# A long convolution by class transforms: all of its sums on VectorE, real and imaginary parts in one instruction

### Which function is being tuned?

```python
def _L0_attn_ref(u, ...):
    res = depthwise_conv3(u @ w_in.T + b_in)        # three parts: x[0], x[1], v
    h = _hyena_filter(...)                          # one filter for each order
    n_fft = 2 * L
    for n in range(ORDER):                          # ORDER = 2
        v_fft = jnp.fft.rfft(v, n=n_fft, axis=-1)
        h_fft = jnp.fft.rfft(h[n], n=n_fft, axis=-1)
        y = jnp.fft.irfft(v_fft * h_fft, n=n_fft, axis=-1)[..., :L]
        v = y * x[:, n]
    return v.transpose(0, 2, 1) @ w_out.T + b_out
```

### What does the change do?

GpSimd does nothing in the two orders any more. VectorE takes over the even sums, the joins, all pair sums, all of `combine` and all eight updates. The intermediate tiles are laid out so that real and imaginary parts lie beside each other, and most of these operations then cover 1024 elements in one instruction. Only the first class of a pair is copied from PSUM by ScalarE; the pair sums read the second class from PSUM directly. The minus sign of the join goes into one of the products. `start_evens` and the first two `even_sums` of the filters stay on GpSimd. The core of the diff:

```diff
-UPDATES = (4, 6, 2, 0, 1, 3)
-POOL_UPDATES = (5, 7)
+UPDATES = (4, 6, 2, 0, 1, 3, 5, 7)
...
-    cv.W4, cv.PLUS, cv.MINUS, cv.C0, cv.S1, cv.S0, cv.C1 = (SUMS[:, i, :] for i in range(7))
+    cv.PLUS, cv.MINUS, cv.C0, cv.C1, cv.W4, cv.S0, cv.S1 = (SUMS[:, i, :] for i in range(7))
+    cv.bases = (SUMS[:, 0:6:5, :], SUMS[:, 1:7:5, :])
+    cv.turned = (SUMS[:, 2:5:2, :], SUMS[:, 3:5, :])
...
-    pool.tensor_tensor(re, base, c, ALU.add if j < 2 else ALU.subtract).then_inc(cv.evened, 1)
-    pool.tensor_tensor(im, s, cv.W4, ALU.add if j < 2 else ALU.subtract).then_inc(cv.evened, 1)
+    half = 0 if j in (0, 3) else 1
+    eng.tensor_tensor(cv.U(n)[:, 2:4, :], cv.bases[half], cv.turned[half], ALU.add if j < 2 else ALU.subtract).then_inc(cv.evened, 1)
...
-    v.tensor_tensor(one[:, 0, :], two[:, 0, :], cv.ODD[:, 0, :], ALU.add).then_inc(cv.halves, 1)
-    v.tensor_tensor(one[:, 1, :], cv.ODD[:, 1, :], two[:, 1, :], ALU.subtract).then_inc(cv.halves, 1)
-    v.wait_ge(cv.halves, 4 * n + 2)
-    v.tensor_tensor(two[:, 0, :], two[:, 0, :], cv.ODD[:, 0, :], ALU.subtract).then_inc(cv.halves, 1)
-    v.tensor_tensor(two[:, 1, :], cv.ODD[:, 1, :], two[:, 1, :], ALU.add).then_inc(cv.halves, 1)
+    v.wait_ge(cv.evened, n + 1)
+    sums, differences = cv.U(n)[:, 0:2, :], cv.U(n)[:, 2:4, :]
+    v.tensor_tensor(sums, differences, cv.ODD[:, :, :], ALU.add).then_inc(cv.halves, 1)
+    v.wait_ge(cv.halves, 2 * n + 1)
+    v.tensor_tensor(differences, differences, cv.ODD[:, :, :], ALU.subtract).then_inc(cv.halves, 1)
...
                 def inverse(r):
                     for i, c in enumerate(classes(r)):
-                        t.wait_ge(joined, 4 * r + 2 * i + 2)
-                        if r >= 1:
-                            t.wait_ge(held, 4 * r - 2 + 2 * i)
+                        t.wait_ge(joined, 2 * r + i + 1)
+                        if r >= 1 and i == 0:
+                            t.wait_ge(held, 2 * r)
+                        elif r >= 1:
+                            t.wait_ge(sums, 2 * r)
...
                 def hold(r):
-                    for i in range(2):
-                        a.wait_ge(inverses, 2 * r + i + 1)
-                        if r >= 1 and i == 0:
-                            a.wait_ge(sums, 4 * r)
-                        for z in range(2):
-                            a.activation(Z[:, i, z, :], m.PS[:, 4 + 2 * i + z, :], ACT.Identity).then_inc(held, 1)
+                    a.wait_ge(inverses, 2 * r + 1)
+                    if r >= 1:
+                        a.wait_ge(sums, 2 * r)
+                    for z in range(2):
+                        a.activation(Z[:, z, :], m.PS[:, 4 + z, :], ACT.Identity).then_inc(held, 1)
...
-            @block.gpsimd
-            def _(pool):
...
@@ multiply, on VectorE
-                        for to, (vz, hz) in enumerate(((0, 0), (1, 1), (0, 1), (1, 0))):
-                            v.tensor_tensor(T[:, i, to, :].rearrange("p (b n) -> p b n", b=B),
-                                            m.PS[:, 2 * i + vz, :].rearrange("p (b n) -> p b n", b=B),
-                                            h[hz], ALU.mult).then_inc(products, 1)
+                        v.tensor_tensor(both(T[:, i, 0:2, :]), both(m.PS[:, 2 * i:2 * i + 2, :]),
+                                        re.to_broadcast([P, 2 * B, D]), ALU.mult).then_inc(products, 1)
+                        v.scalar_tensor_tensor(one(T[:, i, 2, :]), one(m.PS[:, 2 * i + 1, :]), -1.0, im.to_broadcast([P, B, D]),
+                                               ALU.mult, ALU.mult).then_inc(products, 1)
+                        v.tensor_tensor(one(T[:, i, 3, :]), one(m.PS[:, 2 * i, :]), im.to_broadcast([P, B, D]),
+                                        ALU.mult).then_inc(products, 1)
+                    for i in range(2):
+                        v.wait_ge(products, 6 * r + 3 * i + 3)
+                        v.tensor_tensor(T[:, i, 0:2, :], T[:, i, 0:2, :], T[:, i, 2:4, :], ALU.add).then_inc(joined, 1)
+                def sum_pair(r):
+                    v.wait_ge(held, 2 * (r + 1))
+                    v.wait_ge(inverses, 2 * (r + 1))
+                    if r >= 2:
+                        v.wait_ge(combined, 8 * (r // 2))
+                    for to in range(2):
+                        v.tensor_tensor(Q[:, r % 2, 2 * to:2 * to + 2, :], Z[:, :, :], m.PS[:, 6:8, :], SUM_OPS[to]).then_inc(sums, 1)
...
@@ the order of the work on VectorE
                     mix_evens(v, m, cv, o + 1)
-                    split(v, m, cv, at)
-                    split(v, m, cv, at + 1)
-                    multiply(at - PAIRS)
-                    split(v, m, cv, at + 2)
-                    multiply(at - PAIRS + 1)
-                    split(v, m, cv, at + 3)
-                    multiply(at - PAIRS + 2)
+                    start_evens(v, m, cv, o + 1)
+                    spread(at)
+                    spread(at + 1)
                     r = PAIRS * o
-                    sum_too(r + 1, (0, 1, 2, 3))
-                    combine(v, 2 * o, range(8))
+                    multiply(r)
+                    spread(at + 2)
+                    multiply(r + 1)
+                    spread(at + 3)
+                    sum_pair(r)
+                    multiply(r + 2)
+                    sum_pair(r + 1)
+                    combine(2 * o)
                     multiply(r + 3)
-                    sum_too(r + 2, (1, 3))
+                    sum_pair(r + 2)
                     gather(2 * o)
-                    sum_too(r + 3, (1, 3))
-                    combine(v, 2 * o + 1, range(6))
+                    sum_pair(r + 3)
+                    combine(2 * o + 1)
                     gather(2 * o + 1)
                     update(o)
```

More of the change, by code:

```diff
@@ L376, in convolution_state @@
     SUMS = sb("sums", [P, 11, BANK])
-    cv.W4, cv.PLUS, cv.MINUS, cv.C0, cv.S1, cv.S0, cv.C1 = (SUMS[:, i, :] for i in range(7))
+    cv.PLUS, cv.MINUS, cv.C0, cv.C1, cv.W4, cv.S0, cv.S1 = (SUMS[:, i, :] for i in range(7))
+    cv.bases = (SUMS[:, 0:6:5, :], SUMS[:, 1:7:5, :])
+    cv.turned = (SUMS[:, 2:5:2, :], SUMS[:, 3:5, :])
     cv.OD = [SUMS[:, 7 + i, :] for i in range(4)]
-    cv.G = [SUMS[:, i, :] for i in range(8)]
+    cv.odd_terms = SUMS[:, 7:11, :].rearrange("p (z n) t -> p z n t", z=2)
+    cv.GS = SUMS[:, 0:8, :]
     cv.ODD = sb("odd", [P, 2, BANK])
     cv.T = sb("t", [P, 2, 4, BANK])
[L385 to L391, removed]
+    UV = m.X[:, :, :].rearrange("p i d -> p (i d)").rearrange("p (s c n) -> p s c n", s=2, c=4)
+    cv.U = lambda n: (UV if n >= PAIRS else cv.T)[:, n % 2]
+    (cv.h_ready, cv.evens_scaled, cv.odds_scaled, cv.mixed, cv.evened, cv.odd_summed, cv.folded, cv.halves,
+     cv.spectra, cv.updated, cv.based) = (new_semaphore(nc, m, f"cv_{n}") for n in (
+         "h_ready", "evens_scaled", "odds_scaled", "mixed", "evened", "odd_summed", "folded", "halves",
+         "spectra", "updated", "based"))
     return cv
@@ L398, in scale_evens @@
     if tr == 1:
-        a.wait_ge(cv.evened, 2 * PAIRS)
+        a.wait_ge(cv.evened, PAIRS)
     for dst, block_, factor in ((cv.W4, 4, math.sqrt(0.5)), (cv.S1, 6, sin(2, 0)), (cv.C1, 6, cos(2, 0))):
@@ L416, in scale_odds, with start_evens, even_sums @@
         a.activation(dst, v(block_), ACT.Copy, scale=factor).then_inc(cv.odds_scaled, 1)
-def start_evens(pool, m, cv, tr):
-    pool.wait_ge(cv.evens_scaled, 3 * tr + 1)
+def start_evens(eng, m, cv, tr):
+    eng.wait_ge(cv.evens_scaled, 3 * tr + 1)
     if tr >= 2:
[L422 to L427, removed]
+        eng.wait_ge(cv.updated, remade(tr - 1, 0))
+    for dst, op in ((cv.PLUS, ALU.add), (cv.MINUS, ALU.subtract)):
+        eng.tensor_tensor(dst, source(m, tr)(0), cv.W4, op).then_inc(cv.based, 1)
+def even_sums(eng, m, cv, n):
     if n % PAIRS == 0:
-        cv.own.wait()
+        eng.wait_ge(cv.based, 2 * (n // PAIRS) + 2)
     if n % PAIRS in (0, 2):
-        pool.wait_ge(cv.mixed, 4 * (n // PAIRS) + 2 + n % PAIRS)
+        eng.wait_ge(cv.mixed, 4 * (n // PAIRS) + 2 + n % PAIRS)
     if n >= 2:
-        pool.wait_ge(cv.spectra, 2 * (n - 1))
-    re, im = (cv.U(n)[:, 1, z, :] for z in range(2))
+        eng.wait_ge(cv.spectra, 2 * (n - 1))
     j = ORDER[n % PAIRS]
-    base, c, s = (cv.PLUS, cv.C0, cv.S0) if j in (0, 3) else (cv.MINUS, cv.C1, cv.S1)
-    pool.tensor_tensor(re, base, c, ALU.add if j < 2 else ALU.subtract).then_inc(cv.evened, 1)
-    pool.tensor_tensor(im, s, cv.W4, ALU.add if j < 2 else ALU.subtract).then_inc(cv.evened, 1)
+    half = 0 if j in (0, 3) else 1
+    eng.tensor_tensor(cv.U(n)[:, 2:4, :], cv.bases[half], cv.turned[half], ALU.add if j < 2 else ALU.subtract).then_inc(cv.evened, 1)
 def mix_evens(v, m, cv, tr):
@@ L446, in mix_evens @@
     if tr:
-        v.wait_ge(cv.evened, 2 * PAIRS * tr)
+        v.wait_ge(cv.evened, PAIRS * tr)
     v.scalar_tensor_tensor(cv.C0, src, cos(2, 0), cv.S1, ALU.mult, ALU.add).then_inc(cv.mixed, 1)
@@ L469, in split @@
     if n:
-        v.wait_ge(cv.halves, 4 * n)
-    for z in range(2):
```

(126 more changed lines are left out.)

### Where does the old version spend its time?

One profiled execution on the slowest core, in us unless ns is written; L12 is line 12 of the kernel. 1 busy time (PEld: TensorE's weight loads), 2 busy tenths in 40 slices (PEclk: granted clock), 3 DMA queues, 4 the chain that ended last, 5 costly groups with the idle time before them and its releaser, 6 DMA issues. The chain is left out here.

```text
span 1033.2 us, 13200 instructions
## 1 busy us (share of the span) xinstructions
PE 815.9 (79%) x3469; PEld 564.2 (55%) x3469; DVE 685.9 (66%) x1572; ACT 421.4 (41%) x986; POOL 424.5 (41%) x352
## 2 busy tenths in 40 slices
PE   7795977805971786866885788999989999999982
PEld 2343333302430564644453666478878888888851
DVE  4887598999899757656598766556324433335666
ACT  5463401311031354523202335146646666666653
POOL 0630446464757400030055310567737710017774
PEclk9898989956996899888997987999999999999996
DMA  7000000000020133100599165258858855568865
GB/s 268 1 1 15 1 0 0 1 0 0 0 82 0 31 93 89 43 0 1 193 410 408 62 274 253 77 184 246 266 183 248 260 163 161 163 175 266 263 185 155
DMA packets 88959, 134.89 MB, mean 131 GB/s; under 512 B 14104, under 2 KB 72280, under 8 KB 87610
## 3 DMA queue, kind: packets, MB, share of 16 engines
q1 hardware_dynamic: 51938, 83.66, 24.5%
q0 software_dynamic: 9216, 25.18, 7.8%
q10 hardware_dynamic: 27736, 25.22, 7.1%
HBM read 68.87 MB, written 65.14 MB: 130 GB/s over the span
## 5 line engine op out<-in xcount | busy, mean ns | idle before, releaser
L2121 PE MATMUL PS<-EW,ex_xgT 128*128 x756 | 195.7, 382 | 0.6 <-ACT ex_xgT L2187 0.6
L2358 DVE TENSOR_TENSOR IV<-IV,PS 128x128 f32<-128x128 f32 x189 | 54.4, 288 | 145.2 <-ACT IV L2193 142.4
L2121 PEld LDWEIGHTS PS<-EW,ex_xgT 128*128 128x128 f32 x756 | 129.5, 191 | 11.2 <-issue 1.3
L1983 POOL DMA_INDIRECT sorted<-X,ex_row x96 | 98.0, 1021 | 82.5 <-DVE ex_row L2281 53.9
L2134 PE MATMUL PS<-EW,IV 128*128 x378 | 112.8, 381 | 0.2 <-DVE IV L2364 0.2
L2187 ACT ACTIVATE ex_xgT<-PS 128x256 f32<-128x256 f32 x189 | 72.3, 383 | 90.4 <-ACT zeros L2199 83.0
L1991 POOL DMA_INDIRECT IV<-outputs,ex_row x64 | 62.6, 978 | 112.5 <-DMA outputs<-zeros 93.6
L2199 ACT ACTIVATE zeros<-PS 128x256 f32<-128x256 f32 x189 | 72.4, 383 | 29.6 <-PE PS L2134 29.1
L2134 PEld LDWEIGHTS PS<-EW,IV 128*128 128x128 f32 x378 | 71.9, 191 | 10.7 <-issue 1.0
L2106 PE MATMUL PS<-ident,ex_xg 128*128 128x128 f32 x378 | 72.3, 274 | 4.5 <-DMA ex_xg<-sorted 3.9
L2364 DVE COPY IV<-PS 128x128 f32<-128x128 f32 x189 | 54.6, 289 | 24.3 <-PE PS L2128 23.5
(11 more groups left out here) (395 smaller groups left out, 1761.9 us busy)
## 6 DMA issues: line engine op xcount, KB each, us to landing
ex_xg<-sorted SPq DMA_DIRECT2D x189, 128.0 KB
outputs<-zeros ACTq DMA_DIRECT2D x189, 128.0 KB, 2.8
sorted<-zeros SPq DMA_DIRECT2D x2, 6656.0 KB, 40.8
EW<-in_experts SPq DMA_DIRECT2D x8, 1536.0 KB, 21.4
sorted<-zeros SPq DMA_DIRECT2D x1, 11776.0 KB, 48.3
XT<-in_xT SPq DMA_DIRECT2D x4, 512.0 KB, 8.6
X<-in_x SPq DMA_DIRECT2D x4, 512.0 KB, 5.5
out<-X SPq DMA_DIRECT2D x4, 512.0 KB, 3.4
```

What stands on the lines that cost most here:

```text
L1983: pool.indirect_dma_start(m.sorted[b][:, :], bass.IndirectOffsetOnAxis(ap=row[:, i, k:k + 1], axis=0), m.X[:, i, :], None).then_inc(spread ...
L2121: ins = t.matmul(m.PS[:, GB + j % 2, 0:D], XGT[:, j % 2, k, :], weights_of(j, k * D), start=k == 0, stop=k == KD - 1)
L2358: v.tensor_tensor(HG[:, j % 2, :], SG[:, j % 2, :], m.PS[:, 2 + j % 2, P:2 * P], ALU.mult).then_inc(h_ready, 1)
```

### How fast was the old version?

| | before |
|---|---|
| median of 3 runs | 1037.77 us (1036.26 to 1038.53) |
| profiled execution, its own time | 1035.01 us |
| profiled execution, span of the trace | 1033.2 us |
| PE busy in the span | 815.9 us (79%) |
| DVE (VectorE) busy | 685.9 us (66%) |
| ACT (ScalarE) busy | 421.4 us (41%) |
| POOL (GpSimd) busy | 424.5 us (41%) |
| the two orders, first `mix_evens` to last `update` | 122.77 us to 343.53 us of the span |

### Faster or slower?

The edit saved 2.7% of the run time.

The changed kernel takes 1008.62 us (median of 4 runs, 1007.02 to 1009.84) against 1037.01 us for the kernel before on the same chip: a ratio of 0.9728, 95% interval 0.9702 to 0.9753, or 28.4 us less. Its profiled execution took 1009.31 us, with a span of 1007.3 us.

The account below looks back on a forecast made before the run. VectorE, slowed by GpSimd, was taken to bound the convolution; at 94 + 5 = 99 us per order against 109.4, two orders save about 21 us and the start 2 us: 1037.8 - 23 gives about 1015 us, range 1005 to 1024.

Parts of the forecast that it names:

- the engine that bounds the convolution: In two convolution stretches of about 101 us, VectorE is busy for over 93 us, TensorE for 60 to 64.
- its slow sums for disturbed ones: Four sums of odd blocks on VectorE take 2.50 us with GpSimd still, 5.68 us beside it; undisturbed prices should return.
- 72 instructions of 512 and 42 of 1024 elements per order: VectorE's work per order after the change, at 0.61 and 1.19 us each: 94 us.
- 5 us of waits: Added per order for new waits on pair sums and joins and between dependent instructions, giving 99 us.
- The saving in the orders: The two orders of the convolution, each from about 109.4 to 99 us, save about 21 us together.
- The rival: SBUF operands, not GpSimd, make operations slow: 42 moved blocks add about 22 us per order, 1082 us; chance of slower 0.05.
- the first spectra start perhaps 2 us earlier: Ahead of the two orders: the first spectra were to start perhaps 2 us earlier, part of the 23 us saved.
- nothing behind the convolution changes; it shifts: All that follows the two orders was to stay the same and only come earlier.

### Why was the prediction right, and which of its steps were not?

The main cause of the measured gain is that VectorE no longer shares SBUF reads with GpSimd. In the two orders of the convolution, 22.5 of the 220.8 us went (111.3 and 109.4 us became 99.2 and 99.0), although VectorE does more work. When GpSimd was made to read SBUF again for nothing, for 131.8 us in all, the two orders grew by 47.5 us and the kernel took 1056.35 us; when it was kept busy for 121.8 us with memsets, which only write, the kernel took 1008.16 us against 1008.62 us. The size fits too, by an estimate: before, VectorE's 228 instructions of the two orders kept it busy for 205.9 us, where 0.61 us each (eight products from PSUM took 4.87 us) are 139 us, so that some 67 us were lost beside GpSimd; the work moved over brought some 47 us, as VectorE is now busy for 185.6 us.

- The prediction took VectorE for the engine that bounds the convolution and its slow sums for disturbed ones, from one line at two prices: four sums in 2.50 us with GpSimd still, in 5.68 us beside it. Right: with GpSimd silent they take 2.49 us, with its useless reads put back 1216 ns each on average instead of 687. This is what the Trainium skill, "SBUF — State Buffer", section "Who interferes with whom", says: a VectorE instruction with two SBUF inputs contends with a GpSimd instruction that reads SBUF, not with one that only writes, and one with at most one SBUF input, outside VectorE's two-port modes, does not contend. The traces agree: products from PSUM stayed at 678 ns beside those reads, and sums in SBUF at 685 ns beside the memsets.
- It counted 72 instructions of 512 and 42 of 1024 elements per order, 94 us, and added 5 us of waits: 99 us. Right: 99.2 and 99.0 us, of which VectorE was busy for 92.8 us in each and idle for 6.4 and 6.2 us. In the two orders 6.7 us of this idle time were products waiting for TensorE, and 4.3 us the last sum over a pair. The saving in the orders was put at 21 us and was 22.5, since the first order had been longer than the second.
- The rival, that operands in SBUF are slow by themselves and the moved blocks come on top (1082 us), is out by the same measurements. Its price was also too low by its own premise, since most of the moved blocks read SBUF alone and would have cost more than 0.61 us.
- Wrong: "the first spectra start perhaps 2 us earlier". The first order begins 3.1 us later. About 1 us is TensorE waiting, because the even sums of the third filter pair now stand ahead of the odd sums on VectorE and wait for a spectrum. The rest is TensorE's clock in the first product of the filters: from its start to its last two matmuls it took 4.86 us (99.08 to 103.94) instead of 2.65 us (99.23 to 101.88), at a mean granted clock of 0.54 instead of 1.00, so for the most part at the lower of the two levels (1.2 and 2.4 GHz). In both kernels TensorE ended the 16 matmuls ahead of it at 0.50 and was then idle for 1.14 us; why the clock rose later was not tested. These are lines of the timelines of the kernel after, TensorE's and, in the middle, the even sums that wait on VectorE:

```profile
99.08 2.04 PE L748 MATMUL PS<-cv_t,FW 128*128 128x512 f32 x2 [1.14 <-PEq L519]
...
108.51 1.23 DVE L437 TENSOR_TENSOR cv_t<-cv_sums 128x1024 f32<-128x1024 f32 x1 [11.54 <-PE PS L751]
...
116.04 1.12 PE L748 MATMUL PS<-cv_t,FW 128*128 128x512 f32 x2 [0.78 <-DVE cv_t L479]
```

And the first of them in the kernel before:

```profile
99.23 1.10 PE L774 MATMUL PS<-cv_t,FW 128*128 128x512 f32 x2 [1.14 <-PEq L524]
```

- Wrong: "nothing behind the convolution changes; it shifts". The instructions do not change, but their time does: 689.7 us before, 683.2 us after. This is 6.5 of the 25.9 us between the two profiled executions, and it is not shown to belong to the change. With the changed kernel held back by 2.5 us at the end of the convolution the rest took 693.3 us, held back by 5.0 us 685.2 us. TensorE's busy time for the same matmuls made up most of the difference (587.9 us before, 582.3 us after). The clock granted to TensorE in a stretch of 109 us there was 0.88 in the slower kernel before and 0.95 after.

That the total came so close is in part luck: the two misses nearly cancel against each other (5 us too optimistic ahead of the orders, 6.5 us too pessimistic behind them); what remains is that the medians lie 28.4 us apart and the profiled spans 25.9.

Wider instructions brought little: cut back to 512 elements, the orders take 202.5 instead of 198.2 us, 4.3 us. And not every part of the move paid: with the joins alone put back on GpSimd the orders take 189.0 us, 9.2 us less: ten of the sixteen joins took 2.35 to 2.37 us, while VectorE read PSUM or waited for TensorE, and VectorE lost only some 9 us to the 41.4 us of joins. The whole kernel then took 1011.35 us, as 11.1 us more went by behind the convolution. Whether the kernel with those joins is better where the later stages run at the higher clock was not tried.

### What carries over to other kernels?

Before work is shared between VectorE and GpSimd, look for one line of the trace at two prices, and ask where each operand lies: in this kernel GpSimd's reads cost VectorE time only in instructions with two SBUF operands (odd sums 687 to 1216 ns, products from PSUM unchanged at 678), so its work was best put beside instructions that read PSUM. When a change moves a stage in time, read its worth from the stage itself, start to end, and not from the total: here identical instructions behind it took 683 to 694 us, a spread of 11 us, where the whole change brought 28.4.

### What was not expected of the hardware?

GpSimd and VectorE slow each other, about one instruction for one. In the run in which GpSimd reads SBUF for nothing, these are VectorE's four odd sums, and below them the ten sums of GpSimd around them, in the timelines of the two engines:

```profile
153.55 6.76 DVE L459 SCALAR_TENSOR_TENSOR cv_sums<-V,cv_sums 128x512 f32<-128x512 f32 x4
```

```profile
144.41 17.02 POOL L838 TENSOR_TENSOR cv_idle<-V 128x512 f32<-128x512 f32 x10 [77.21 <-DVE cv_t L858]
```

Each engine takes about 1.7 us for one instruction (6.76 / 4 and 17.02 / 10), where VectorE alone takes 0.62 us (2.49 / 4). GpSimd's ten are a mean: the first, beside products from PSUM, took 1.26 us, and two that lie inside the odd sums 3.38 us together. The kernel before shows the same in GpSimd's timeline, first beside VectorE's products from PSUM, then beside its odd sums:

```profile
143.89 1.27 POOL L868 TENSOR_TENSOR cv_t<-cv_t 128x512 f32<-128x512 f32 x1 [11.74 <-DVE cv_t L921]
...
150.53 1.71 POOL L438 TENSOR_TENSOR X<-cv_sums 128x512 f32<-128x512 f32 x1
```

The 1.7 us are less than the two undisturbed times one after the other (0.62 + 1.27 us). That a delay of 5.0 us cost no more than one of 2.5 us was the other surprise: medians of 1017.33 and 1021.5 us, with single executions that overlap.
